# Two convolutions of the second image, and the work beside the offset steps, in another order

**Profile.** The page is one execution under the profiler, slowest core; times in us unless marked ns, Lnnn a source line. Parts: engine busy times, 40 slices in busy tenths (PEclk is TensorE's granted clock), DMA queues, the critical chain, the costliest instruction groups (busy, mean ns, idle before and its releaser), DMA issues.

```text
span 547.8 us, 7188 instructions; the slowest of 8 cores (545.1 to 547.8 us)
## 1 busy us (share of the span) xinstructions
PE 478.9 (87%) x2324; PEld 288.5 (53%) x2324; DVE 327.1 (60%) x750; ACT 355.2 (65%) x833; POOL 115.0 (21%) x137
## 2 busy tenths in 40 slices
PE   0399989999786998789999989999998999999990
PEld 0344435555332454556666666654675666676660
DVE  3502277999775488777665886552556555456304
ACT  1246544332321434899998997675899999999733
POOL 1000004677402067442220322010100121000000
PEclk9999999999887998799999999999999999999996
DMA  8767625213000121111101110421111111121403
GB/s 186 203 151 168 149 50 118 65 43 93 20 0 3 52 76 40 51 34 39 46 27 45 45 44 25 135 64 35 50 53 48 45 46 46 53 56 42 151 0 122
DMA packets 17203, 37.25 MB, mean 68 GB/s; under 512 B 5889, under 2 KB 7957, under 8 KB 17032
## 3 DMA queue, kind: packets, MB, share of 16 engines
q1 hardware_dynamic: 17160, 36.74, 24.8%
HBM read 17.66 MB, written 6.65 MB: 44 GB/s over the span
## 4 chain that ended last, share of the span: by engine, by line
PE 48%; ACT 19%; issue 16%; DVE 10%; SPq 3%; DMA 2%; POOL 1%; ACTq 0%; POOLq 0%; DVEq 0%
PE pair L1771 8%; PE pair L1782 7%; ACT pair L1123 6%; PE pair L1754 6%; PE pair L1688 5%; PE pair L1815 5%; PE pair L1725 4%; ACT S L1127 3%; ACT sampled L1101 3%; PE pair L1726 3%; PE pair L1703 2%; PE pair L1696 2%; PE pair L1704 2%; PE pair L1798 1%; DVE xp L1367 1%
## 5 line engine op out<-in xcount | busy, mean ns | idle before, releaser
L1497 DVE SCALAR_TENSOR_TENSOR S<-pair,S 121x280 f32<-121x280 f32 (+1 forms) x180 | 86.8, 482 | 89.6 <-ACT S L1127 78.3
L1123 ACT ACTIVATE pair<-pair 121x560 f32<-121x560 f32 (+1 forms) x180 | 126.4, 702 | 21.5 <-PE pair L1815 20.8
L1771 PE MATMUL pair<-S,gT 121*128 121x225 f32 (+3 forms) x416 | 133.2, 404 | 3.3 <-DMA gT<-pixels 0.9
L1782 PE MATMUL pair<-sampled,def_w 128*128 128x280 f32 (+2 forms) x378 | 123.6, 415 | 0.7 <-ACT sampled L1101 0.7
L1101 ACT ACTIVATE sampled<-pair 128x225 f32<-128x225 f32 (+2 forms) x208 | 86.1, 416 | 14.9 <-PE pair L1771 14.1
L1367 DVE SCALAR_TENSOR_TENSOR xp<-pair,gw,vp 128x448 f32<-128x448 f32 x119 | 77.6, 678 | 18.5 <-PE pair L1726 17.2
L1127 ACT ACTIVATE S<-pair 121x280 f32<-121x280 f32 (+1 forms) x180 | 81.0, 450 | 0.1
L1771 PEld LDWEIGHTS pair<-S,gT 121*128 121x128 f32 x416 | 68.6, 192 | 20.0 <-ACT sampled L1101 6.6
L1782 PEld LDWEIGHTS pair<-sampled,def_w 128*128 128x128 f32 x378 | 68.8, 189 | 16.2 <-ACT sampled L1101 4.6
L941 POOL TENSOR_TENSOR y_im<-y_im,xp 128x448 f32<-128x448 f32 x40 | 42.9, 1073 | 62.6 <-DVE xp L1373 57.8
L1815 PE MATMUL pair<-R,sel 101*121 101x280 bf16 (+1 forms) x180 | 43.0, 322 | 10.4 <-DVE S L1497 9.5
(11 more groups left out here) (165 smaller groups left out, 566.1 us busy)
## 6 DMA issues: line engine op xcount, KB each, us to landing
gT<-pixels SPq DMA_DIRECT2D x220, 55.0 KB
stage<-xp SPq DMA_DIRECT2D x48, 130.2 KB, 2.4
stage<-xp SPq DMA_DIRECT2D x72, 72.2 KB, 2.1
x<-in_x SPq DMA_DIRECT2D x2, 896.0 KB, 7.6
pixels<-sampled SPq DMA_DIRECT2D x10, 168.0 KB
out<-d_im SPq DMA_DIRECT2D x1, 1568.0 KB, 5.6
x<-in_x SPq DMA_DIRECT2D x2, 672.0 KB, 9.3
out<-vp SPq DMA_DIRECT2D x3, 448.0 KB, 3.6
```

The costliest lines, as they stand in the source:

```text
L1123: nc.scalar.activation(both, both, ACT.Abs).then_inc(ax_ready.sem, 1)
L1497: nc.vector.scalar_tensor_tensor(to, bank[2 * (q % 2) + 1][0:SRC, 0:columns(q // TAPS)], -1.0, to, ALU.add, ALU.mult).then_inc(p_ready.sem, 1)
L1771: mm(bank[BANKS["sample", i, k][0][0]][:, 0:nt * SIZE[b] * SIZE[j]], gT_of[i % 2][:, j, :], s_of(i)[:, t0:t0 + nt, :, START[j]:START[j] + ...
L1782: last = mm(bank[BANKS["conv", i, p][0][0]][:, 0:n], def_w[:, t, :], samples_of(i)[:, t, at:at + n], start=t == 0, stop=t == TAPS - 1)
```

**Timings so far.**

| | before |
|---|---|
| time, median of 3 (lowest to highest) | 551.53 us (548.54 to 551.54) |
| profiled execution: time / span of the slowest core | 549.62 us / 547.8 us |
| busy share of the span: PE, DVE, ACT, POOL | 87%, 60%, 65%, 21% |
| PE busy, clock granted, 150 to 155 us | 5.00 of 5 us, 0.53 |
| PE busy, clock granted, 160 to 165 us | 3.37 of 5 us, 1.00 |
| PE busy, clock granted, 170 to 175 us | 3.39 of 5 us, 0.82 |
| PE busy, clock granted, 200 to 205 us | 5.00 of 5 us, 1.00 |
| eviction of image 1's last c1 (ACT L1029) | 0.73 us |
| PE idle ahead of row matmul 2 (L1674), ahead of the pixels (L1798) behind it | 0.35 us, 0.65 us |
| x1 normalised (ACT L1015), start and duration | 166.95 us, 1.72 us |
| last offset step of image 0 (L1754), start | 210.81 us |

**Computes.**

```python
# stage 1, on gn(x)
k = relu(bn(conv3x3(x, ke_w, groups=8)))                        # ke
w = relu(bn(conv1x1(stack(x, k), em1_w, groups=2)))             # em1 -> h
w = gn(conv1x1(w, em2_w, groups=2) + em2_bias)                  # em2; nine weights per pixel and group
v = bn(conv1x1(x, c1_w, groups=2))                              # c1 -> vp
y = relu(bn(sum over the 9 taps of shifted(v) * w))             # taps
gap = (y + k).mean((2, 3))                                      # gap
a = softmax(relu(bn(gap @ se1_w + b)) @ se2_w + b)              # hidden, logits, att
x1 = x + y * a[0] + k * a[1]                                    # x1
# stage 2, on gn(x1)
offset = conv3x3(gn(x1), offset_w) + offset_b                   # off: dy, dx for 9 taps
out = x1 + relu(gn(deform_conv(gn(x1), offset, deform_w)))      # hats, samples, conv
```

**Change tried.** In the attention and x1 chain, image 1's last em1 stands ahead of y_relu, and the eviction of it (h) behind; c1 stands behind x1_mean, and its eviction (v) behind x1_norm. Beside the offset steps, the three parts of the tap weights all stand at step 3, in banks 7, 6 and 5; the taps of image 1's first three chunks stand at the odd steps from 5 on (seven groups), and the ten pixel groups in pairs at the odd steps from 5 on, in banks 6 and 7 by turns.

```diff
--- before.py
+++ after.py
@@ -194,8 +194,8 @@
 
 EARLY = 3
 BESIDE_OFF = 3
-TAPS_AT = BESIDE_OFF + 3
-ROW_BANKS = ((7, 3, 6), (7, 6, 7))
+TAPS_AT = BESIDE_OFF + 2
+ROW_BANKS = ((7, 3, 6), (7, 6, 5))
 BY_PE = (1, 3, 5)
 FINISH = CHUNKS
 
@@ -271,16 +271,17 @@
 
 
     out += [*em1(1, last - 1), ("em2", 1, last - 2), *ke(1, last)[2:], ("w_stats", 1, last - 2), ("h_low", 1, last - 1)]
-    out += [("y_relu", 0, last), ("gap", 0), ("hidden", 0), *c1(1, last), ("logits", 0), ("exp", 0), *em1(1, last), ("att", 0), ("x1_diag", 0)]
+    out += [("em1", 1, last), ("y_relu", 0, last), ("h", 1, last), ("gap", 0), ("hidden", 0)]
+    out += [("logits", 0), ("exp", 0), ("att", 0), ("x1_diag", 0)]
     beside_x1 = [("em2", 1, last - 1)]
 
     out += [("x1_mm", 0, c) for c in BY_PE]
     for c in range(0, CHUNKS, 2):
         out += [("x1_dve", 0, c)]
         out += [("x1_dve", 0, c - 1)] if c else []
-    out += [*beside_x1, ("x1_moments", 0), ("x1_mean", 0), ("keep_clock", 5), ("x1_scale", 0)]
+    out += [*beside_x1, ("x1_moments", 0), ("x1_mean", 0), ("c1", 1, last), ("keep_clock", 5), ("x1_scale", 0)]
     out += [("x1_norm", 0, i) for i in range(NORM_PIECES)]
-    out += [("r_clear", 0), ("h_low", 1, last), ("w_stats", 1, last - 1)]
+    out += [("r_clear", 0), ("v", 1, last), ("h_low", 1, last), ("w_stats", 1, last - 1)]
 
 
     early = []
@@ -297,14 +298,15 @@
             out += [("w_mean", 1), ("w_var", 1)]
         elif u == 2:
             out += [("w_scale", 1), *[("diag", 1, p) for p in range(3)]]
-        elif u < TAPS_AT:
-            out += [("rows", 1, u - BESIDE_OFF), ("weights", 1, u - BESIDE_OFF), ("w_low", 1, u - BESIDE_OFF)]
-        else:
-            beside_off = steps - TAPS_AT
-            v = u - TAPS_AT
+        elif u == BESIDE_OFF:
+            out += [("rows", 1, 0), ("rows", 1, 1), ("weights", 1, 0), ("weights", 1, 1), ("w_low", 1, 0)]
+            out += [("rows", 1, 2), ("weights", 1, 2), ("w_low", 1, 1), ("w_low", 1, 2)]
+        elif u % 2:
+            beside_off = (steps - TAPS_AT + 1) // 2
+            v = (u - TAPS_AT) // 2
             out += early[v * len(early) // beside_off:(v + 1) * len(early) // beside_off]
-        if BESIDE_OFF <= u < BESIDE_OFF + PIX_GROUPS:
-            out += [("pixels", 0, u - BESIDE_OFF)]
+        if u % 2 and TAPS_AT <= u < TAPS_AT + PIX_GROUPS:
+            out += [("pixels", 0, u - TAPS_AT), ("pixels", 0, u - TAPS_AT + 1)]
         if t == TAPS - 1:
             out += [("off_split", 0, i)]
 
@@ -418,7 +420,7 @@
             else:
                 take(("tap", n, u), u % 4 if step is None else side(step))
         elif stage == "pixels":
-            take((stage, *at), 6)
+            take((stage, *at), 6 + at[1] % 2 if at[0] == 0 else 6)
         elif stage == "off" and at[2] == 0:
             take(("off", *at[:2]), 4 + at[1] if at[0] == 0 else 7)
         elif stage == "step":
```

**Effect.** New time over old: 0.9898, so faster.

The changed kernel took 545.43 us (median), the kernel before 550.91 us beside it. The ratio is 0.9898 (95% interval 0.9878 to 0.9917): 1.02% faster, about 5.6 us (4.6 to 6.7). The forecast was 547.7 us, a gain of 3.8 us.

A forecast was written before the change was run, and what follows sets the result against it. The prediction took two chains of waits, with no engine full, to bound the kernel. Net gains of 2.3 us (attention and x1) and 1.5 us (beside the offset steps) summed to 3.8 us: 551.5 - 3.8 = 547.7 us, range 544.3 to 550.9.

The forecast's parts named there:

- within 1%: Whole kernel: time within 1% of the kernel before, chance 0.72, against 0.22 for faster by over 1%.
- Both waits that it named: Two chains of waits: image 0's attention to x1's normalisation; image 1's group norm and tap weights to the last offset step.
- the saved changes between offset and other matmuls: Beside the offset steps: seven groups of taps instead of eleven save 4 x 0.2 = 0.8 us on TensorE.
- the loss at the end: Last group of taps: VectorE's burst, now four taps long, gives 0.3 us back.
- the attention chain: Attention to x1's normalisation: moved em1 and c1 take some 3.0 us off, c1's eviction costs 0.73 us, net 2.3 us.
- The 1.3 us: Ahead of the x1 sums: with em1 and c1 moved, the logits and the attention come about 1.3 us sooner.
- The strongest way to a slower kernel: x1 matmuls: half clock falls on them, ending 6 us later, about 554 us; slower by over 1% had chance 0.06.
- The two waits between the row matmuls: TensorE's waits of 0.35 and 0.65 us between the three row matmuls go, as these get banks of their own.
- the forecast had 1.5: Beside the offset steps: about 1.8 us less from row matmuls and taps, 0.3 us given back, net 1.5 us.

**Why the prediction was right in direction and short in size.**

**The cause.** The change made the kernel 1.02% faster (ratio 0.9898, 0.9878 to 0.9917), about 5.6 us, by two gains of like size that add. The new order in the attention and x1 chain alone gave 0.9934 and brought the end of the span 2.7 us forward; the new order beside the offset steps alone gave 0.9944 and 3.0 us. The forecast was 3.8 us (547.7 us; measured 545.43, inside the range of 544.3 to 550.9), and "within 1%" was called likelier than the 1.02% that came. Both waits that it named are the ones that went. Its sum left out a gain by the clock (1.0 us), priced the saved changes between offset and other matmuls too low (0.8 us for some 2.3), and priced the loss at the end too low (0.3 for 0.9).

**Right in the sum, not in its parts: the attention chain.** The forecast said that em1 fills TensorE's idle time ahead of the hidden matmul, c1 a wait of x1's mean, that the x1 sums come about 3.0 us sooner (1.3 us by the attention, 1.7 us behind it), and that c1's eviction costs the first offset step 0.73 us of it, 2.3 us net. Measured on the median of eight cores: x1's moments 2.8 us sooner, 0.56 us lost to the eviction, 2.23 us net. The 1.3 us was read on a core whose c1 ran at half clock. Four cores did so (c1 in 1.68 to 1.86 us), and against these the attention came 1.0 to 1.3 us sooner; the other four had c1 in 1.02 us, and against these it came no sooner (VectorE's first x1 step 6.74 us behind the last ke matmuls before, 6.79 us after the change). So this part, too, goes with the clock, and that 2.3 us fits the median is in part luck: the first offset step came 1.5 to 1.9 us sooner against four cores and 2.6 to 2.9 us against the other four. What all share is the work behind the attention, which took 10.3 us instead of 12.4, as VectorE no longer waited 2.0 to 2.4 us for TensorE's first chunk.

**Missed: the clock.** The strongest way to a slower kernel was that the x1 matmuls would run at half clock, as c1 and em1 no longer stand before them, and end 6 us later. It came on two of eight cores and cost 0.36 us there: three of the x1 matmuls took 1.30 to 1.70 us instead of 0.92 to 1.02, and x1's moments came 17.42 us behind the last ke matmuls instead of 17.06; on the other six all ran at the full 2.4 GHz. Before, TensorE idled 2.46 us, and on the slowest core c1 and em1 behind it were granted 0.51 of the clock, which is 1.2 GHz; with em1 in that idle time both ran at full clock. The first offset step too went from 1.72 us at half clock on all eight cores to 0.96 us on six and 1.15 us on a seventh, with c1 in the wait ahead of it. That term, absent from the sum, is 1.0 us (from the first offset step to the matmul that averages the tap weights 5.05 us instead of 6.02). It was isolated: with c1 back in its old place that stretch took 6.02 us, and with eight more unread matmuls in the wait, c1 still in its old place, 4.72 us. The page "TensorE: Matmul & The Clock Gate" of the Trainium skill (Part 1, What's actually happening) says that the clock has two states, half and full, set by how busy the engine has lately been. The runs agree: the same work went from 1.72 to 0.96 us by filler alone. It is no certainty: with the attention order alone, the same up to this point, only three of eight cores had it.

**Missed in size: the groups of taps.** An offset step is followed by a group of matmuls of the other shape, the taps, and each such group costs TensorE time at its ends. The forecast priced "seven groups instead of eleven" at 4 x 0.20 us, what the first tap behind an offset step takes beyond a later one. That 0.20 us is there (0.40 instead of 0.20), but an offset step pays too: alone it takes 0.89 us, two together 1.65, 0.13 us less for the pair. Together 0.33 us a group; two offset steps with four tap matmuls each take 3.82 us, and 3.48 us as one group. The count was short as well: there were twelve groups of taps, and three more of a row matmul with pixels, which the change made into one, so fifteen became eight. Seven times 0.33 is 2.3 us, an estimate from these rows. With the taps put back to every step TensorE took 2.56 us more for six groups, of which 2.0 us are the changes and the rest is one wait for VectorE. An offset matmul uses 32 columns of the array, and three or four of them stand side by side; a tap matmul uses all of it. The page "TensorEngine Tiling (Array Packing)" of the Trainium skill (Key Properties) has a rule for this: changing the tiling mode drains TensorE. The runs fit it, but show only the sum of the costs at each change, not a drain as such.

**Missed, against it: the tail.** Four taps in a row at the end were to give back 0.3 us. VectorE's tail behind TensorE's last tap grew from 0.82 to 1.71 us, 0.9 us.

**Right, with the wrong reason: the row matmuls.** The two waits between the row matmuls (0.35 and 0.65 us) went, as forecast. But they were laid to the banks, and with the third row matmul back in bank 7 they stayed away and the kernel took the same (ratio to before 0.9905; the traces show 0.26 us for the bank). They went because the row matmuls no longer alternate with pixel transposes in bank 6. Rows together and pixels away from them, with taps still at every step, gave 1.05 us of the time from the first row matmul to the last offset eviction (34.19 us instead of 35.24), net of one group of taps more; taps at every second step gave the other 1.74 us. Together 2.8 us, where the forecast had 1.5.

**What stays open.** Row matmuls in the changed kernel ran partly or wholly at half clock on three of eight cores (3.41 to 4.18 us for the three instead of 2.2). These three have the longest spans of that execution (541.7 to 542.6 us, the others 538.3 to 540.3), and the kernel's time is that of the slowest core. It is not shown to come of the change: with c1 back one core had it (3.45 us), and with taps at every step one (4.18 us); no run took it apart. All counts of cores at one clock or the other come from one execution of each kernel. That c1's eviction costs 0.56 us is read from the traces; a kernel with c1 in a bank of its own was not tried, so whether the 0.56 us can be had is not shown.

**What to carry to other kernels.**

Where TensorE waits for a chain of small steps, put into the wait its own work that stands elsewhere on the path: the gain is the work's duration and also the clock of what follows, which here was worth another 1.0 us. Then look at who used the moved work's PSUM bank before and after it, as it was worth 0.56 us and, in one run, 1.34 us. Count each change between matmuls of different array shapes (here 0.33 us there and back), at both of its ends, and group them, but keep the last group ahead of a dependent eviction short, since what the other engine has left then is paid in full (0.9 us). Read a step's duration on all cores before it goes into a sum: the one core read here had c1 in 1.86 us, and half of the cores had it in 1.02 us.

**What the runs showed of the hardware that was not expected.**

- Eight more 128-column matmuls without use in a wait (18 in place of 10) took the matmuls behind it from half clock to full, wholly or in part (0.96 to 1.26 us instead of 1.72), on seven of eight cores, though on three of them 1.55 us or more of idle time still stood between; that was worth 1.1 us. On the eighth the 18 matmuls ran at half clock themselves (4.19 us instead of 2.25), and so did the step behind them, with no idle time between.
- The same program is granted different clocks on different cores at the same place: the first offset step took 0.96, 1.15 or 1.72 us in one execution of the changed kernel, and in the kernel before c1 took 1.02 us on four cores and 1.68 to 1.86 us on four.
- A change between narrow matmuls side by side and full-width ones costs TensorE 0.33 us there and back, at full clock: 0.20 us on the first full-width matmul and 0.13 us on the narrow group.
